# Layer-0 FFN of a two-layer block: residual and beta summed in PSUM by TensorE, VectorE's add moved behind the quantisation

**Profiler page.** How to read it: one execution, slowest core, us unless ns; L and a number is a source line. 1 busy time by engine, 2 the same in 40 slices (tenths; PEclk the granted TensorE clock), 3 DMA queues, 4 the chain that set the end, 5 groups by cost and what they waited for, 6 DMA issues and landing times.

```text
span 1720.4 us, 41466 instructions
## 1 busy us (share of the span) xinstructions
PE 1402.4 (82%) x10969; PEld 1129.6 (66%) x10970; DVE 1258.9 (73%) x4102; ACT 730.4 (42%) x1472; POOL 879.5 (51%) x1235
## 2 busy tenths in 40 slices
PE   8882666665664388889999999999999999999976
PEld 5671444443463255568888888888888888888854
DVE  5747999999847477777667777776776677767757
ACT  2212333333232288884444444444444444444445
POOL 0002666666610677635555555555555555555545
PEclk9777788878755599999999999999999999999988
DMA  6000000000030355465566655556666555555666
GB/s 216 1 1 0 1 0 0 0 0 0 1 83 0 79 98 99 96 119 142 130 133 140 141 131 128 134 137 130 132 132 147 125 137 128 136 137 127 138 160 215
DMA packets 145909, 165.85 MB, mean 96 GB/s; under 512 B 16304, under 2 KB 95984, under 8 KB 145680
## 3 DMA queue, kind: packets, MB, share of 16 engines
q1 hardware_dynamic: 137040, 146.72, 37.5%
q0 software_dynamic: 8768, 18.11, 3.8%
HBM read 128.83 MB, written 35.94 MB: 96 GB/s over the span
## 4 chain that ended last, share of the span: by engine, by line
PE 45%; DVE 9%; issue 6%; ACT 3%; DMA 2%; DVEq 1%; SPq 1%; POOL 0%; ACTq 0%; POOLq 0%
PE bank L1459 15%; PE bank L1481 8%; PE bank L1489 6%; PE bank L1466 5%; PE bank L1519 5%; DVE sc L1757 3%; PE bank L1438 2%; DVE hh L1677 2%; ACT sc L1589 1%; ACT pt L1583 1%; PE bank L1504 1%; PE bank L1442 1%; PE bank L1508 1%; DMA wdm<-moe_slot_rows 1%; DMA kst<-qk_parts 1%
## 5 line engine op out<-in xcount | busy, mean ns | idle before, releaser
L1814 POOL TENSOR_SCALAR sc<-sc,rmx 128x256 f32<-128x256 f32 x768 | 384.9, 512 | 409.3 <-DVE rmx L1757 407.0
L1757 DVE CUSTOM_DVE_ANT_0 sc<-bank,decay 128x256 f32<-128x256 f32 x1024 | 386.5, 419 | 263.5 <-PE bank L1519 261.2
L1583 ACT ACTIVATE pt<-bank 128x512 f32<-128x512 f32 x512 | 305.0, 596 | 251.0 <-PE bank L1481 240.7
L1481 PE MATMUL bank<-ident,sc 128*128 128x128 f32 x2048 | 317.0, 276 | 7.3 <-POOL sc L1814 5.2
L1459 PE MATMUL bank<-yx,wst 128*128 128x128 f32 x2208 | 276.1, 278 | 5.6 <-DVE yx L1714 5.6
L1459 PEld LDWEIGHTS bank<-yx,wst 128*128 128x128 f32 x2208 | 258.9, 192 | 24.0 <-DVE yx L1713 10.2
L1481 PEld LDWEIGHTS bank<-ident,sc 128*128 128x128 f32 x2048 | 242.7, 142 | 25.7 <-ACT pt L1583 7.6
L1519 PE MATMUL bank<-kst,qst 96*128 96x256 bf16 x1024 | 200.7, 278 | 26.4 <-DMA kst<-qk_parts 15.7
L867 PE MATMUL bank<-wgu,f_xqT 128*128 128x352 f32 x256 | 114.8, 607 | 85.9 <-DVE f_hq L686 84.9
L1578 ACT ACTIVATE hh<-bank 128x512 f32<-128x512 f32 x138 | 82.5, 598 | 235.3 <-PE bank L1459 235.3
L1466 PE MATMUL bank<-wdm,hh 128*128 x1104 | 150.5, 279 | 9.0 <-issue 9.0
(11 more groups left out here) (272 smaller groups left out, 2185.8 us busy)
## 6 DMA issues: line engine op xcount, KB each, us to landing
wst<-in_w_gate_t_dram SPq DMA_DIRECT2D x141, 256.0 KB, 2.9
wst<-in_w_up_t_dram SPq DMA_DIRECT2D x141, 256.0 KB, 3.6
qk_parts<-qkp SPq DMA_DIRECT2D x32, 384.0 KB
qst<-qk_parts SPq DMA_DIRECT2D x192, 64.0 KB
kst<-qk_parts SPq DMA_DIRECT2D x192, 64.0 KB
xr<-moe_x_rows SPq DMA_DIRECT2D x144, 65.0 KB, 3.2
xT<-in_h_t_dram SPq DMA_DIRECT2D x8, 512.0 KB, 8.7
y<-moe_slot_rows SPq DMA_DIRECT2D x8, 512.0 KB, 16.9
```

What stands on the lines that cost most here:

```text
L1481: mm = pe.transpose(T_BANK[u % 2][:, c * S + i * P:c * S + (i + 1) * P], sc[u % 4][:, i * S + c * P:i * S + (c + 1) * P], ident[:, :])
L1583: act.activation(pt[u % (2 * HG)][:, :], T_BANK[u % 2][:, :], ACT.Exp, scale=-1.0).then_inc(exped, 1)
L1757: ins = dve.tensor_tensor_reduce(sc[s % 4][:, i * S:(i + 1) * S], S_BANK[s % 2][:, i * S:(i + 1) * S], decay[:, i * S:(i + 1) * S], 1.0, - ...
L1814: pool.tensor_scalar(sc[s % 4][:, i * S:(i + 1) * S], sc[s % 4][:, i * S:(i + 1) * S], -1.0, rmx[:, q:q + 1], ALU.mult, ALU.add).then_inc( ...
```

**Starting point.**

| what | value |
|---|---|
| time, median of three | 1721.89 us |
| profiled execution: time, span | 1722.21 us, 1720.4 us |
| VectorE busy over the span | 1258.9 us (73%) |
| TensorE matmul busy over the span | 1402.4 us (82%) |
| FFN stage: first and last gate_up matmul (L867) start | 155.6 us, 456.4 us |
| VectorE L686 (hidden) in 180 to 440 us | 27 instructions |
| VectorE idle before L722 in 180 to 440 us | 6.6 us, for L718 |
| GpSimd `ly * gamma` (L760), `+ beta` (L762), `x + ly` (L765), median of one | 1273, 1267, 1482 ns, 16 of each |
| VectorE L628 `f_xs`, min / median / max | 180 / 442 / 872 ns |
| ScalarE L800 `f_ly`, median of one | 489 ns |
| VectorE, last adds of the stage (L718) | start at 471.04 and 477.73 us |

**Task.**

```python
xn = _layernorm(x)
x = x + _L0_attn_ref(xn, ...) + _L0_ffn_ref(xn, w_gate, w_up, w_down)

def _L0_ffn_ref(x, w_gate, w_up, w_down):       # widths 128 -> 352 -> 128
    gate = fp4_linear(x, w_gate)                # fp4_linear: both sides go through
    y = fp4_linear(x, w_up)                     # fp4_quant_dequant in blocks of 16, then a product
    h = jax.nn.silu(gate) * y
    return fp4_linear(h, w_down)
```

**Patch.**

`ly` becomes a ring of two buffers of 256 columns, one for each batch, with the same space in all. ScalarE fills one buffer per batch at the head of its step, GpSimd only multiplies it by gamma, and TensorE adds it to the down bank by a product with the identity, and beta by a product of a row of ones with the row of beta. VectorE's add of the bank to x now brings all three. It stands behind quantize(b) and no longer in front of it.

```diff
 def add_ffn(b):                                  # VectorE
     dve.wait_ge(ffn_ready, b + 1)
-    dve.wait_ge(ly_added, p + 1)
     dve.tensor_tensor(x[:, bass.ds(b * S, S)], x[:, bass.ds(b * S, S)], D_BANK[:, 0:S], ALU.add)\
...
     hidden(i * 2, 0)
+    quantize(i * 2, 0, i + 2 if at_most(i, NP - 3) else None)
     if at_least(i, 1):
-        add_ffn(i * 2 - 2, i - 1)
-    quantize(i * 2, 0, i + 2 if at_most(i, NP - 3) else None)
+        add_ffn(i * 2 - 2)
     hidden(i * 2 + 1, 1)
+    quantize(i * 2 + 1, 1)
     if at_least(i, 1):
-        add_ffn(i * 2 - 1, i - 1)
-    quantize(i * 2 + 1, 1)
+        add_ffn(i * 2 - 1)
...
-def residual(p):                                 # GpSimd
-    pool.wait_ge(ly_ready, p + 1)
-    v = ly[:, :].rearrange("p (k d) -> p k d", d=D)
-    pool.tensor_tensor(v, v, gamma[:, :].unsqueeze(1).broadcast_to((P, 4, D)), ALU.mult).then_inc(ly_scaled, 1)
-    pool.wait_ge(ly_scaled, p + 1)
-    pool.tensor_tensor(v, v, beta[:, :].unsqueeze(1).broadcast_to((P, 4, D)), ALU.add).then_inc(ly_done, 1)
-    pool.wait_ge(ly_done, p + 1)
-    v = x[:, bass.ds(p * 2 * S, 2 * S)]
-    pool.tensor_tensor(v, v, ly[:, :], ALU.add).then_inc(ly_added, 1)
+def residual(b, j):
+    pool.wait_ge(ly_ready, b + 1)
+    v = ly[j][:, :].rearrange("p (k d) -> p k d", d=D)
+    pool.tensor_tensor(v, v, gamma[:, :].unsqueeze(1).broadcast_to((P, 2, D)), ALU.mult).then_inc(ly_scaled, 1)
...
     if at_least(i, 1):
         hidden(i * 2 - 1, 1)
-    residual(i)
+    residual(i * 2, 0)
     if at_most(i, NP - 3):
         tokens(i + 2)
     hidden(i * 2, 0)
+    residual(i * 2 + 1, 1)
...
-def attention(p):                                # ScalarE
-    if at_least(p, 1):
-        act.wait_ge(ly_added, p)
-    for k in range(4):
+def attention(b, j):                             # first in step(b, j)
+    if at_least(b, 2):
+        act.wait_ge(ffn_ready, b - 1)
+    for k in range(2):
...
                                                  # TensorE, down(b, j)
-            mm = pe.matmul(D_BANK[:, k * D:(k + 1) * D], hqT[j][0:m, o:o + P], wdn[0:m, c * D:(c + 1) * D],
-                           start=(c == 0), stop=(c == DC - 1))
+            pe.matmul(D_BANK[:, k * D:(k + 1) * D], hqT[j][0:m, o:o + P], wdn[0:m, c * D:(c + 1) * D],
+                      start=(c == 0), stop=False)
+        if k == 0:
+            pe.wait_ge(ly_scaled, b + 1)
+        pe.matmul(D_BANK[:, k * D:(k + 1) * D], ident[:, :], ly[j][:, k * D:(k + 1) * D], start=False, stop=False)
+        mm = pe.matmul(D_BANK[:, k * D:(k + 1) * D], ones[0:1, :], beta[0:1, :], start=False, stop=True)
     mm.then_inc(ffn_ready, 1)
```

More of the change, by code:

```diff
@@ L605, in build @@
         xqT, hqT = ring("f_xqT", S), ring("f_hqT", 2 * DC * P)
-        ly = sb0("f_ly", [P, 2 * S])
+        ly = ring("f_ly", S)
         mr, mr2 = sb0("f_mr", [P, NT]), sb0("f_mr2", [P, NT])
@@ L616, in build @@
         hqT_full, hqT_copied, ffn_ready, ffn_added = sem("f_hqT_full"), sem("f_hqT_copied"), sem("f_ffn_ready"), sem("f_ffn_added")
-        mr2_ready, ly_ready, ly_scaled, ly_done = sem("f_mr2"), sem("f_ly_ready"), sem("f_ly_scaled"), sem("f_ly_done")
-        ly_added = sem("f_ly_added")
+        mr2_ready, ly_ready, ly_scaled = sem("f_mr2"), sem("f_ly_ready"), sem("f_ly_scaled")
         ffn = Count(sem("f_dve"))
@@ L713, in quantize, with add_ffn @@
                             ffn.mark(g)
-                def add_ffn(b, p):
+                def add_ffn(b):
                     dve.wait_ge(ffn_ready, b + 1)
-                    dve.wait_ge(ly_added, p + 1)
                     dve.tensor_tensor(x[:, bass.ds(b * S, S)], x[:, bass.ds(b * S, S)], D_BANK[:, 0:S], ALU.add)\
@@ L745, in _ @@
                 for b in (NB - 2, NB - 1):
-                    add_ffn(b, NP - 1)
+                    add_ffn(b)
                 ln_finish(dve, ffn, var_ready, std_ready, 3)
@@ L793, in norm @@
                     ins.then_inc(fx_norm, 1)
-                def attention(p):
-                    if at_least(p, 1):
-                        act.wait_ge(ly_added, p)
-                    for k in range(4):
-                        t = p * 4 + k
-                        ins = act.activation(ly[:, k * D:(k + 1) * D], y[:, bass.ds(t * D, D)], ACT.Identity,
+                def attention(b, j):
+                    if at_least(b, 2):
+                        act.wait_ge(ffn_ready, b - 1)
+                    for k in range(2):
+                        t = b * 2 + k
+                        ins = act.activation(ly[j][:, k * D:(k + 1) * D], y[:, bass.ds(t * D, D)], ACT.Identity,
                                              bias=mr2[:, bass.ds(t, 1)], scale=rstd2[:, bass.ds(t, 1)])
@@ L825, in step @@
                 def step(b, j):
+                    attention(b, j)
                     if at_most(b, NB - 2):
@@ L835, in body @@
                         norm(i + 2)
-                    attention(i)
                     step(i * 2, 0)
```

**Estimate beforehand.** VectorE was taken to bound the FFN stage, busy 45.97 of 50 us. 14 x (0.7 - 1.8) + 2.5, about -13 us, gave 1709 us, between 1697 and 1727; faster by over 0.2% at 0.70.

**Outcome.** Slower: a run takes 3.7% more time than it did.

The changed kernel takes 1788.86 us (median of 4 executions, 1782.43 to 1791.99) against 1722.05 us before; the ratio is 1.0366, with a 95% interval of 1.0313 to 1.042. It is slower by 3.7%. The profiled execution has a span of 1785.0 us, 64.6 us more than before.

A forecast was written before the change was run, and what follows sets the result against it.

The forecast's parts named there:

- the forecast gain of 13 us: FFN stage: 14 pairs of batches at 0.7 us lost against 1.8 gained, plus 2.5 us for the tail; about -13 us.
- VectorE's add no longer waits for the down product: FFN stage, VectorE: the add behind the quantisation saves waits of 5.2 us in 13 pairs, 0.4 us per pair.
- VectorE is held up less by GpSimd: FFN stage, VectorE: less contention gives back 1.0 us on the inverse-scale multiply and 0.4 us on the small scale step per pair.
- pushes back ScalarE's norm for the next quantisation: FFN stage: down, grown to an estimated 2.7 us, runs ahead of gate_up and delays the norm; 0.7 us new waiting per pair.
- rival: FFN stage: down and gate_up wholly at slow clock, norm 3.3 us late per pair, about 1745 us; slower by over 0.2%: 0.18.
- The tail of the stage grows by 2 to 3 us: End of the FFN stage, all at the slow clock: down(30) delays turn_h(31), adding 2 to 3 us.

**Why the prediction was wrong.**

**The main cause was not in its sum at all.** The prediction looked at the FFN stage of the first layer and put the effect on every other stage at nothing, without a reason. That is the step that failed. Of the 64.6 us that the profiled execution got longer, 57.0 us lie in the second layer (1115.5 us from first to last score before, 1172.5 after), of which no line was changed: the change makes TensorE's program 128 instructions longer ahead of the second layer's loop, and at its new place the loop's code is fetched again in nearly every pass (eight to ten packets on q8 in nine of ten). The kernel before, with 128 empty instructions put where TensorE stands idle and nothing else changed, took 1784.14 us, against 1730.1 us without them on the same chip. The changed kernel with 64 more empty instructions took 1727.71 us, a ratio of 1.0011 (0.9985 to 1.0038) to the kernel before. That interval also leaves out the forecast gain of 13 us: with the place of the code put right, the change shows no gain.

How it works, as the runs show it: the second layer's loop is 1,597 TensorE instructions long. So many stand in the trace of the kernel before between two branches back, as those at 1110.6 and 1187.5 us: 668 matmuls, 668 weight loads and 261 others; the changed kernel has the same 1,597 from 1129.5 to 1211.6 us. Code comes to the core on the queues that the page calls "instruction", and each packet on q8, one of the two, has 16384 bytes in all eight traces (1.72 MB in 105 in the changed kernel). With the loop where it was, or 192 or 256 instructions further on, q8 carries 23 or 24 packets in the whole execution and none from 980 to 1640 us. Moved by 128 it carries 105 or 114, about nine in a pass, and TensorE stands still for up to 4.3 us at a time near the turn of a pass. Behind such a pause the granted clock is 0.50, as from 1050 to 1056 us in the changed kernel, where the kernel before has 1.00 at the same place. The pauses themselves are 27.8 us in eight turns, 3.5 us each, while a pass with packets is 5 to 9 us longer than one before; that the slow clock makes the rest is argued from these rows and not tested alone.

How many instructions a packet stands for can be counted. Between the branches at 767.3 and 881.0 us the kernel before runs 2,336 TensorE instructions and q8 carries nine packets, one for 260; from the first to the ninth it is 2,017 instructions, one for 252. The second count gives 242 to 262 in the eight traces. The block of 256 instructions in the expectations is an estimate that fits these counts; the exact number was not measured. With 256 the loop is 1597 / 256 = 6.2 blocks long. If it begins 68 to 127 instructions behind the head of a block in the kernel before, it touches seven blocks in the three placements without packets and eight in the one with them. Where it begins was not measured, so a limit between seven and eight touched blocks fits the four placements but isn't shown, and one pass of the changed kernel took 77.2 us at the bad place too, with a single packet, at 1045.4 us. Why code that touches eight blocks is mostly fetched again, and why a pass then fetches nine packets, is open.

**Step by step, for the FFN stage.** It was forecast to gain about 13 us and lost 4.6 us in the profiled execution; with the same stage and 128 empty instructions behind it, it lost 1.7 us.

- *VectorE's add no longer waits for the down product, 0.4 us per pair of batches.* Right: the 5.2 us of waits are gone.
- *VectorE is held up less by GpSimd, 1.4 us per pair.* Right, and in size. The multiply by the inverse scale fell from a mean of 1812 to 1259 ns, which is 1.1 us in a pair, and the small scale step from 580 to 181 ns, 0.4 us. (The median of 442 ns that the forecast named for that step would have given only 0.26 us.) Not all of it stayed: the second conversion step of 704 columns rose from a mean of 524 to 701 ns, 0.35 us in a pair.
- *The down product, now ahead of gate_up (the product for gate and up), pushes back ScalarE's norm for the next quantisation: 0.7 us of new waiting per pair.* Right in kind, too small by a factor of three. VectorE waited 22.1 us for the norm and 6.7 us for silu in 13 pairs, 2.2 us per pair. The forecast priced the down product at 2.7 us, and kept for its rival the case that both products run at the slow clock, which is 0.50: before, it was granted from 309 to 314 us, where the gate_up of 4.20 us in the earlier trace rows begins. They did so nearly in full: TensorE stood idle for 3.63 us, the granted clock was 1.00 from 294 to 295 us, 0.82 in the next and 0.50 from 296 to 302 us, without a gap in TensorE's work. The down product took about 4.5 us (294.64 to 299.15) and gate_up 4.26 us, where at 1.00 they took 3.0 us (284.50 to 287.51) and 2.63 us. The new waits cost about what the two gains brought.
- *The tail of the stage grows by 2 to 3 us.* Wrong: from the start of the last hidden product to that of the last add it took 15.5 us before and 14.2 after. The tail ran at 0.50 before (464 to 480 us), as the forecast had it, but at 1.00 in the changed kernel (464 to 484 us).
- *The rival: both products wholly at the slow clock, the norm 3.3 us late in each pair, about 1745 us.* It was the right mechanism, priced too high (2.2 us of waits); it too left out the second layer.

**The two halves of the change.** With only the add moved behind the quantisation, the kernel took 1734.51 us, ratio 1.0056 (1.0024 to 1.0087), and the FFN stage 9.6 us more. The scale step, now beside GpSimd's residual work, took 0.6 us more in each pair. A down product of 12 matmul records took 2.90 us after 6.85 us of idleness, against 1.60 us before, but VectorE waited only 2.2 us for the norm in 260 us. With only the sum put on TensorE, VectorE had 21.5 us less to do in 260 us, but waited 27.6 us for the down product instead of 5.2; the kernel took 1746.88 us, of which 16.4 us are the 128 empty instructions it was run with, and no gain of the stage is shown. So the sum frees time on VectorE, and waits for TensorE's longer down product take its place. Whether a down product that stays at the full clock would keep the gain is only argued; no run has it.

**What to carry to other kernels.**

A change in one stage of a program moves the code of every stage behind it, and a loop that ran without fetching its code again can begin to fetch it in its passes: here 128 instructions cost 57 us, and 64 more gave them back. After any change of instruction count, compare the packets of the instruction queues (q8, q14) by stretch in both profiles, and if they appear inside a loop, put empty instructions where the engine stands idle before judging the change itself. And when work is moved from a bound engine to one that stands idle ahead of it, read from the trace at which clock the burst behind the idle time runs, and price all of it there: here the products behind 3.63 us of idleness ran nearly wholly at 0.50.

**What the runs showed of the hardware that was not expected.**

- An increment of a semaphore on TensorE took about 138 ns (17.7 us for 128), so empty instructions at the head of a block cost their full time (1805.1 us); in 23 us of idle time the stretch grew by 1.3 us only (118.3 against 117.0 us; 1784.14 us in all).
- Behind a pause of 3.23 us at the turn of the second layer's loop, TensorE's granted clock was 0.50 from 1050 to 1056 us, where the kernel before, without the pause, had 1.00.
- TensorE stayed at a clock of 0.50 from 296 to 302 us while its matmuls were busy for all of the 6.00 us, and was at 1.00 from 304 to 308 us.
- The 704-column multiply on VectorE took 0.88 us at 289.96 us in the changed kernel and 0.89 us at 466.06 us before, where GpSimd stood still, and 1.67 us at 298.60 us and 1.68 us at 294.99 us before, where a GpSimd operation of 1.39 us ran beside a part of it.
- The kernel before itself spread from 1721.58 to 1732.59 us over 13 executions on the last chip, 0.6%, which is more than the 0.3% that an effect of the FFN stage alone comes to (4.6 us); stages of the traces were needed to see it. The executions at 1728 us and more have a mean granted clock of 0.892 to 0.896, those at 1723 us and less 0.899 to 0.901.
